# Attention scores of the second and third inner layers taken from row sums on VectorE instead of transposes and small matmuls on TensorE

### What is the reference?

```python
# x: (16, 512, 256), attn_w: (3, 512), W1: (3, 256, 1024), W2: (3, 1024, 256)
for l in range(3):
    si = x @ attn_w[l, :256]
    sj = x @ attn_w[l, 256:]
    scores = si[:, :, None] + sj[:, None, :] + attn_b[l]
    scores = jnp.where(scores >= 0, scores, 0.2 * scores)
    scores = jnp.where(mask, scores, -jnp.inf)
    attn = jax.nn.softmax(scores, axis=-1)
    agg = jnp.einsum('bij,bjd->bid', attn, x)
    h = layernorm(x + agg, g1[l], beta1[l])
    ff = jax.nn.gelu(h @ W1[l] + b1[l], approximate=False) @ W2[l] + b2[l]
    x = layernorm(h + ff, g2[l], beta2[l])      # = n * g2[l] + beta2[l]
```

### What does the change do?

For L1.1 and L1.2 the stages xT0, xT1 and s are gone from TensorE, with their copies out of PSUM on ScalarE and VectorE. In their place VectorE multiplies each normalized tile in HX by a row of score weights and sums along the row, once for each of the two score halves (stages sx0, sx1); the weights are g2 times attn_w, broadcast to all partitions, prepared once at the start together with the constants beta2 . attn_w, which go into the bias ab_sb. GpSimd's affine of x now waits until the scores of its half are made, and all of GpSimd's affine rows are issued as one 128x256 instruction for each tile, where it was one for each half (and one for four tiles where beta2 of the last layer is added to X1). The order in HALF is a new one throughout; only its lines around the two places are shown. Not shown: the loads of the weights, the counts that go with them, and the other lines of HALF.

```diff
--- before.py
+++ after.py
@@ -82,59 +82,58 @@
...
-        ("middle", "L1.0", "f210 f211"), ("ending", "L3", "xT0"), ("ending", "L2", "sum1"),
-        ("middle", "L1.1", "xT0"), ("middle", "L1.0", "f212"), ("ending", "L3", "v0"),
-        ("ending", "L2", "norm1"), ("middle", "L1.0", "f213"), ("ending", "L3", "xT1"),
-        ("middle", "L1.0", "xsum1 xnorm1 xa1"), ("ending", "L3", "load qk0"), ("middle", "L1.1", "xT1"),
-        ("ending", "L3", "sq0"), ("middle", "L1.1", "s bc"), ("ending", "L3", "sr0"), ("middle", "L1.1", "zs0"),
-        ("ending", "L3", "v1"), ("middle", "L1.1", "mx0 zs1 exp0 mx1"), ("ending", "L3", "qk1"),
...
+        ("ending", "L3", "xT0"), ("ending", "L2", "sum1"), ("middle", "L1.0", "xnorm0 f210 f211"),
+        ("middle", "L1.1", "sx0"), ("middle", "L1.0", "xa0"), ("ending", "L3", "v0"),
+        ("middle", "L1.0", "f212"), ("ending", "L2", "norm1"), ("middle", "L1.0", "f213"),
+        ("ending", "L3", "xT1"), ("middle", "L1.0", "xsum1"), ("ending", "L3", "load"),
+        ("middle", "L1.0", "xnorm1"), ("ending", "L3", "qk0"), ("middle", "L1.1", "sx1"),
+        ("ending", "L3", "sq0 sr0"), ("middle", "L1.0", "xa1"), ("middle", "L1.1", "bc zs0 mx0"),
...
+        ("middle", "L1.1", "f113"), ("ending", "L3", "sr5"), ("middle", "L1.1", "xsum0"),
+        ("ending", "L3", "uT17"), ("middle", "L1.1", "xnorm0 f210"),
+        ("ending", "L3", "ex21 uT18 ex22 uT19 ex23"), ("middle", "L1.1", "f211"), ("middle", "L1.2", "sx0"),
+        ("middle", "L1.1", "xa0"), ("ending", "L3", "sq6"), ("middle", "L1.1", "f212"),
+        ("ending", "L3", "uT20 ex24 sr6 uT21 ex25 uT22 ex26 uT23 ex27"), ("middle", "L1.1", "f213"),
+        ("ending", "L3", "sq7"), ("middle", "L1.1", "xsum1"),
+        ("ending", "L3", "pv2 uT24 ex28 pc2 sr7 uT25 ex29 uT26"), ("middle", "L1.1", "xnorm1"),
+        ("ending", "L3", "ex30 uT27 ex31 rr1 rt0 uT28"), ("middle", "L1.2", "sx1"),
+        ("ending", "L3", "uT29 uT30"), ("middle", "L1.1", "xa1"), ("ending", "L3", "uT31 rb0 rt1"),
+        ("middle", "L1.2", "bc"), ("ending", "L3", "rb1 hn0"), ("middle", "L1.2", "zs0"),
...
@@ -172,15 +171,15 @@
...
-        aw_sb = sb("aw_sb", [P, L, DC, 2])
+        aw_sb = sb("aw_sb", [P, DC, 2])
+        awr_sb = sb("awr_sb", [P, L - 1, 2, D])
-        g2t_sb = sb("g2t_sb", [P, L, DC])
-        beta2t_sb = sb("beta2t_sb", [P, L, DC])
...
@@ -233,6 +232,10 @@
         q_sb = [chunks(R[s][:]) for s in range(SLOTS)]
         k_sb = [chunks(X[s][:]) for s in range(SLOTS)]
 
+        def row_sums(s):
+
+            return top[s][:].rearrange("p t k -> p (t k)")[:, 0:2 * NT].rearrange("p (t k) -> p t k", k=2)
+
         def score_tile(s, n):
 
             place = n % (2 * NT)
@@ -265,7 +268,8 @@
 
         uses = [("xT L0", DC), ("v L0", NT), ("bc L0", 1), ("pT L0", NT)]
         for k in L1K:
-            uses += [(f"xT0 {k}", DC), (f"xT1 {k}", DC), (f"s {k}", 1), (f"bc {k}", 1), (f"pT {k}", NT)]
+            uses += [(f"xT0 {k}", DC), (f"xT1 {k}", DC), (f"s {k}", 1)] if k == L1K[0] else []
+            uses += [(f"bc {k}", 1), (f"pT {k}", NT)]
 
             uses += [(f"hT0 {k}", DC), (f"g0 {k}", 2 * FQ), (f"hT1 {k}", DC), (f"g0 {k}", FC - 2 * FQ), (f"g1 {k}", FC)]
...
@@ -310,6 +314,8 @@
+        row_summed = signal("row_summed", [(k, 2 * NT) for k in L1K[1:]])
+        scored = signal("scored", [(k, 2) for k in L1K[1:]])
@@ -384,10 +390,10 @@
...
@@ -505,13 +512,15 @@
 
             def affine(s, it, key, half, dst, gain, shift):
                 l = L1K.index(key[:4])
-                at = half_rows(half)
                 pool.wait_ge(normed.sems[s], normed.value(it, key, half))
-                pool.tensor_tensor(dst[:, at, :], HX[s][:, at, :], gain[:, l:l + 1, :].broadcast_to([P, HT, D]), ALU.mult)\
-                    .then_inc(affine_half.sems[s], 1)
+
+                for t in tiles(half):
+                    last = pool.tensor_tensor(dst[:, t, :], HX[s][:, t, :], gain[:, l, :], ALU.mult)
+                last.then_inc(affine_half.sems[s], 1)
                 pool.wait_ge(affine_half.sems[s], affine_half.value(it, key, half))
-                pool.tensor_tensor(dst[:, at, :], dst[:, at, :], shift[:, l:l + 1, :].broadcast_to([P, HT, D]), ALU.add)\
-                    .then_inc(affine_done.sems[s], 1)
+                for t in tiles(half):
+                    last = pool.tensor_tensor(dst[:, t, :], dst[:, t, :], shift[:, l, :], ALU.add)
+                last.then_inc(affine_done.sems[s], 1)
 
             def after_sum(half):
                 def stage(s, it, key):
@@ -542,10 +551,14 @@
                     if key == L1K[0] and half == 0:
                         pool.wait_ge(sent.sems[s], it.times(32, 32))
                         hold(pool, "gpsimd")
+
+                    pool.wait_ge(scored.sems[s], scored.value(it, L1K[L1K.index(key) + 1], half))
+                    hold(pool, "gpsimd")
                     affine(s, it, key + " x", half, X[s], g2_sb, beta2_sb)
                     if key == L1K[0] and half == 1:
-                        pool.tensor_tensor(X1[s][:], X1[s][:], beta2_sb[:, L - 1:L, :].broadcast_to([P, NT, D]), ALU.add)\
-                            .then_inc(x1_shifted.sems[s], 1)
+                        for t in range(NT):
+                            last = pool.tensor_tensor(X1[s][:, t, :], X1[s][:, t, :], beta2_sb[:, L - 1, :], ALU.add)
+                        last.then_inc(x1_shifted.sems[s], 1)
                 return stage
 
             def load_next(s, it, key):
@@ -589,11 +602,27 @@
                 else:
                     l = L1K.index(key)
                     dve.tensor_tensor(c1_sb[:, l], c1_sb[:, l], PT2[:, 1, l, 0:D], ALU.add).then_inc(folded[key], 1)
-                    dve.tensor_scalar(aw_sb[:, l, :, 0], aw_sb[:, l, :, 0], -1.0, None, ALU.mult).then_inc(folded[key], 1)
-                    dve.memset(ab_sb[:, l], 0.0).then_inc(folded[key], 1)
-                    dve.wait_ge(folded[key], 3)
-                    dve.tensor_scalar(ab_sb[:, l, :, 0], PT2[:, 1, 3, l:l + 1].broadcast_to([P, NT]), -1.0, None, ALU.mult)\
-                        .then_inc(folded[key], 1)
+                    bias = PT2[:, 1, 3, l:l + 1].broadcast_to([P, NT])
+                    if l == 0:
+                        dve.tensor_scalar(aw_sb[:, :, 0], aw_sb[:, :, 0], -1.0, None, ALU.mult).then_inc(folded[key], 1)
+                        dve.memset(ab_sb[:, l], 0.0).then_inc(folded[key], 1)
+                        dve.wait_ge(folded[key], 3)
+                        dve.tensor_scalar(ab_sb[:, l, :, 0], bias, -1.0, None, ALU.mult).then_inc(folded[key], 1)
+                    else:
+
+                        row = awr_sb[:, l - 1]
+                        shifts = PT2[:, 1, 3, 2 * P - 2 * l:2 * P - 2 * l + 2]
+                        dve.tensor_scalar(row[:, 0], row[:, 0], -1.0, None, ALU.mult).then_inc(folded[key], 1)
+                        dve.wait_ge(folded[key], 2)
+                        hold(dve)
+                        for k in range(2):
+                            dve.tensor_tensor_reduce(PT2[:, 2 + k, l - 1, :], row[:, k], beta2_sb[:, l - 1], 1.0, 0.0, ALU.mult, ALU.add,
+                                                     shifts[:, k:k + 1]).then_inc(folded[key], 1)
+                        dve.wait_ge(folded[key], 4)
+                        dve.tensor_tensor(row, row, g2_sb[:, l - 1:l].broadcast_to([P, 2, D]), ALU.mult).then_inc(folded[key], 1)
+                        dve.tensor_tensor(ab_sb[:, l, :, 0], shifts[:, 0:1].broadcast_to([P, NT]), bias, ALU.subtract)\
+                            .then_inc(folded[key], 1)
+                        dve.tensor_copy(ab_sb[:, l, :, 1], shifts[:, 1:2].broadcast_to([P, NT])).then_inc(folded[key], 1)
                     dve.wait_ge(folded[key], N_FOLDED[key])
 
             dve.wait_ge(consts, N_CONSTS)
@@ -622,12 +651,7 @@
                     u = Use(s, it, f"xT {key}" if half is None else f"xT{half} {key}", 1)
                     dve.wait_ge(u.filled, u.turn)
                     there, here = XT[s][:, 1, cols], u.bank[:, 0:cols.stop - cols.start]
-                    if key in L1K[1:]:
-                        l = L1K.index(key) - 1
-                        dve.tensor_scalar(there, here, g2t_sb[:, l, 1:2], beta2t_sb[:, l, 1:2], ALU.mult, ALU.add)\
-                            .then_inc(u.evacuated, 1)
-                    else:
-                        dve.tensor_copy(there, here).then_inc(u.evacuated, 1)
+                    dve.tensor_copy(there, here).then_inc(u.evacuated, 1)
                 return stage
 
             def scores_of_x(s, it, key):
@@ -635,6 +659,23 @@
                 dve.wait_ge(u.filled, u.turn)
                 dve.tensor_tensor(s12[s][:], u.bank[:, 0:NT * 2].rearrange("p (t k) -> p t k", k=2),
                                   ab_sb[:, L1K.index(key)], ALU.add).then_inc(u.evacuated, 1)
+
+            def scores_of_rows(half):
+                def stage(s, it, key):
+
+                    l = L1K.index(key)
```

(45 more changed lines are left out.)

### What does the profiler show before the change?

How to read it: one execution, slowest core, us unless ns; L and a number is a source line. 1 busy time by engine, 2 the same in 40 slices (tenths; PEclk the granted TensorE clock), 3 DMA queues, 4 the chain that set the end, 5 groups by cost and what they waited for, 6 DMA issues and landing times.

```text
span 3896.9 us, 60670 instructions
## 1 busy us (share of the span) xinstructions
PE 3453.9 (89%) x18816; PEld 2690.3 (69%) x18816; DVE 2408.7 (62%) x6661; ACT 2204.8 (57%) x4383; POOL 695.6 (18%) x684
## 2 busy tenths in 40 slices
PE   6789989898998989989898898989989899898976
PEld 5667767767777677777777677677767777677653
DVE  3366676666657566676666756566666666766554
ACT  2256556565564746556575564746646565565633
POOL 1211121121212111121121211112121121211110
PEclk8799999999999999999999999999999999999988
DMA  5000000000000000000000000000000000000000
GB/s 129 0 1 12 7 12 7 6 6 6 12 7 6 6 6 12 7 12 6 1 12 7 12 7 6 7 7 12 6 12 7 1 12 6 12 7 1 1 6 6
DMA packets 42354, 39.73 MB, mean 10 GB/s; under 512 B 10017, under 2 KB 40993, under 8 KB 42017
## 3 DMA queue, kind: packets, MB, share of 16 engines
q1 hardware_dynamic: 33568, 27.17, 2.4%
q0 software_dynamic: 8448, 8.39, 1.5%
HBM read 35.55 MB, written 8.39 MB: 11 GB/s over the span
## 4 chain that ended last, share of the span: by engine, by line
PE 48%; issue 33%; DVE 8%; ACT 5%; POOL 5%; DVEq 0%; DMA 0%; POOLq 0%; ACTq 0%; SPq 0%
PE acc L1188 7%; PE work L1174 7%; PE acc L1152 6%; PE work L1097 4%; PE acc L1223 4%; PE acc L1254 3%; POOL rstd L503 3%; PE acc L1235 3%; PE work L1203 2%; PE acc L1283 2%; PE work L1067 2%; PE work L1110 2%; ACT PT L1000 2%; PE work L1235 2%; PE work L1138 1%
## 5 line engine op out<-in xcount | busy, mean ns | idle before, releaser
L1174 PE MATMUL work<-XT,w_sb 128*128 128x256 f32 x3072 | 740.6, 389 | 79.6 <-ACT XT L972 60.9
L503 POOL TENSOR_TENSOR rstd<-var_eps,minus_half 128x2 f32<-128x2 f32 x320 | 233.5, 730 | 3027.9 <-DVE var_eps L727 3027.9
L1188 PE MATMUL acc<-w_sb,gT 128*128 128x256 f32 x3072 | 741.3, 389 | 0.0
L1174 PEld LDWEIGHTS work<-XT,w_sb 128*128 128x128 f32 x3072 | 565.6, 192 | 215.5 <-issue 60.1
L1188 PEld LDWEIGHTS acc<-w_sb,gT 128*128 128x128 f32 x3072 | 588.4, 196 | 101.2 <-issue 22.8
L982 ACT ACTIVATE gT<-work,b_sb 128x256 f32<-128x256 f32 x768 | 346.4, 473 | 227.0 <-PE work L1174 222.5
L1152 PE MATMUL acc<-X,PT 128*128 128x256 f32 x1536 | 359.8, 388 | 32.0 <-ACT PT L950 31.3
L1152 PEld LDWEIGHTS acc<-X,PT 128*128 128x128 f32 x1536 | 292.1, 194 | 86.9 <-issue 48.5
L711 DVE COPY PT<-work 128x512 f32<-128x512 f32 x160 | 110.2, 688 | 237.4 <-PE work L1138 234.7
L718 DVE BATCH_NORM_STATS2 stats<-R 128x6 f32<-128x256 f32 x640 | 240.9, 418 | 11.0
L1152 PE MATMUL acc<-V,PT 128*128 128x256 f32 x1024 | 234.7, 382 | 4.0 <-ACT PT L950 3.8
(11 more groups left out here) (146 smaller groups left out, 6015.0 us busy)
## 6 DMA issues: line engine op xcount, KB each, us to landing
HX<-in_x SPq DMA_DIRECT2D x16, 512.0 KB, 3.9
pos<-in_adj POOLq DMA_DIRECT2D x16, 512.0 KB, 5.5
out<-X SPq DMA_DIRECT2D x32, 256.0 KB, 2.1
w_sb<-in_L_gnn_W SPq DMA_DIRECT2D x6, 1024.0 KB, 7.9
g_sb<-in_L_gnn_g SPq DMA_DIRECT2D x6, 128.0 KB, 4.7
c_sb<-in_L_gnn_beta SPq DMA_DIRECT2D x3, 128.0 KB, 4.3
PT<-in_L_gnn_b SPq DMA_DIRECT2D x3, 128.0 KB, 5.5
beta_sb<-in_L_gnn_beta SPq DMA_DIRECT2D x1, 384.0 KB, 7.7
```

Source lines behind the costliest of these rows:

```text
L503: pool.tensor_tensor(rstd[s][:, half_rows(half)], var_eps[s][:, half_rows(half)], minus_half[:], ALU.pow)\
L1174: last = pe.matmul(u.bank[:, 0:HN], w1_sb[:, l, c, f * P:(f + 1) * P], XT[s][:, c, half * HN:(half + 1) * HN], start=(c == 0), stop=(c == ...
L1188: last = pe.matmul(acc[s][half][:, i, :], gT[s][:, f, i * P:(i + 1) * P], w2_sb[:, l, f, :], start=(f == 0 and i == 0), stop=(f == FC - 1) ...
```

### How fast was the old version?

| | before |
|---|---|
| median of 3 runs | 3895.77 us (3891.89 to 3896.2) |
| profiled execution, own time | 3898.82 us |
| its span | 3896.9 us |
| PE (TensorE matmul) busy | 3453.9 us, 89% |
| DVE (VectorE) busy | 2408.7 us, 62% |
| ACT (ScalarE) busy | 2204.8 us, 57% |
| POOL (GpSimd) busy | 695.6 us, 18% |
| mean granted TensorE clock | 0.946 of full speed |
| chain that ended last | PE 48%, issue 33%, DVE 8%, ACT 5%, POOL 5% |
| stretch 1900 to 1920 us | PE 12.93, DVE 17.12, ACT 8.02 us busy of 20 |
| stretch 1780 to 1800 us | PE 20.00, DVE 9.82, ACT 19.07 us busy of 20 |

### What did the forecast say?

The prediction took TensorE (PE 89% busy) as the bound: 90 to 100 us leave it, about four fifths reach the end, so 3,896 less 80 gives 3,815 us, between 3,770 and 3,875; chance of faster by over 0.2% 0.82.

### Did it help?

Run time went down by 2.2%.

The changed kernel takes 3811.99 us (median of four runs, 3797.81 to 3817.61) where the kernel before, timed beside it, takes 3895.98 us: a ratio of 0.9781, 95% interval 0.9767 to 0.9794, 84 us less. Its profiled execution has a span of 3813.8 us at a mean granted TensorE clock of 0.961.

What follows compares the result with a forecast made beforehand.

Steps and rivals of the forecast that it cites:

- TensorE's removed work: L1.1 and L1.2, 32 times: eight transposes and the score matmuls leave TensorE, which loses about 90 to 100 us.
- priced at 28 us: Transposes of L1.1 and L1.2: four hold TensorE's stream 0.44 us, so 32 times eight are 28 us.
- About four fifths of the removed time reach the end: Whole kernel: about four fifths of TensorE's removed time shortens the end, 80 us off 3,896.
- The sums were priced at 4.0 us: VectorE, L1.1 and L1.2: eight row sums each time, 4.0 us, about 3 us net of two copies, 95 to 100 in all.
- far from a limit: VectorE over the whole kernel: brought to 2,505 us, still far below TensorE's 3,360.
- The strongest case to the other side: Row sums before L3's work in VectorE's queue, TensorE waiting: 98 plus 10 us on path, about 3,910 us; chance slower 0.11.
- without effect on the end: GpSimd over the whole kernel: more, shorter instructions, at 18% busy, do not move the end time.

### Why the prediction of 3,815 us was right in the time, and where its steps were not

The forecast was 3,815 us (3,770 to 3,875), from 90 to 100 us less work on TensorE, of which four fifths were to reach the end. Measured: 3811.99 us against 3895.98.

**The main cause.** The new scores take TensorE out of the way from one layer to the next. With the new order and GpSimd's rows by halves in both, the kernel took 3937.93 us with the old scores and 3791.19 us with the new: 147 us less. The change as made also contains a new order in which the stages are issued, which alone made the old scores 42 us slower (3895.98 to 3937.93), and the tile-by-tile rows on GpSimd, which cost 21 us (3791.19 to 3811.99): -147 + 42 + 21 is the measured -84. The 147 us belong to the new scores as a whole, with the wait of GpSimd's affine rows for them. In the profiles of these two kernels TensorE is idle for the same time (484.8 and 483.5 us) and busy for 152 us less: 112 us are the removed matmuls and transposes, the other 40 us are the same matmuls done faster, which goes with a higher granted clock (0.950 and 0.970).

**TensorE's removed work: somewhat too small, and wrong in what it is worth.** The forecast priced it at 90 to 100 us; the two groups of matmuls and transposes shrank by 113 us. Most of the difference is the transposes, priced at 28 us from one place where four of them held the stream for 0.44 us; their group shrank by 38.8 us. But with as much work put back on TensorE unread, nobody waiting for its results, the kernel was only 34 us slower than the change (3845.56), because half of it filled idle time. The old scores in the same order took 92 us more than that (3937.93), although their GpSimd rows were the faster ones, by halves; if the 21 us of those rows simply add, the distance is 147 less 34, 113 us, an estimate. It is not the time of TensorE's instructions. Between the two profiled executions 44 us of it are idle time, among it TensorE waiting 61.0 us for the normalized rows (14.8 in the change) and 25.5 us for the copies out of PSUM, and 40 us are busy time for as many matmuls, as large as the difference in clock loss, one minus the mean granted clock, times the span (197 us against 158). The copies on ScalarE and VectorE differ as well. These parts were not run apart.

**"About four fifths of the removed time reach the end": near in the sum, not in the mechanism.** 84 of 113 us arrived, three quarters. They are made up otherwise: 113 us removed, 16 us more from TensorE's other instructions, 46 us lost to more idle time. In the old order, adjusted only where it had to be, the new scores gained 19 us, not 80: TensorE's busy time fell by 100 us and its idle time rose by 80. The rest came only through the new order, 63 us better (3875.24 to 3811.99), mainly because TensorE waits 84 us less for copies ahead of the first feed-forward matmuls and the value matmuls; the forecast gave the order no term of its own.

**VectorE: priced too high, and valued too low.** The sums were priced at 4.0 us for each layer and graph, 129 us in all, and 95 to 100 us net of what is removed; VectorE's total rose by 51.4 us. The price added 422 and 82 ns for each sum, but a sum starts every 0.35 us and its read-out runs beside the next one, so that sums and read-outs took 93.7 us. Other instructions got shorter, the norms into X from 524 to 432 ns (23 us) and L2's masked maximum from 1126 to 879 ns (16 us), and others longer, by 32 us: the masked maxima of L0 and L1, and the leaky ReLU and the negated maximum behind the masked maxima. The forecast called VectorE far from a limit, yet its work costs: with the sums over 8 columns instead of 256, which gives wrong scores but takes only 63 us of them away, the kernel was 42 us faster (3769.82). The strongest case to the other side, that the row sums stand in front of L3's work on VectorE, is not what was seen: with the short sums TensorE's waits for L3's keys and masked minima were as long (43.9 and 25.4 us) as in the change (44.4 and 23.4 us).

**GpSimd "without effect on the end": wrong.** At 20% busy it moved the time in both directions: back to two tiles for each instruction gained 21 us, and letting its affine rows run beside the row sums cost 46 us.

**The clock, and the luck.** The clock was not in the sum. The mean granted clock rose from 0.946 to 0.961, 61 us less full-speed time lost, part of it while idle: TensorE's instructions other than the removed ones took only 16 us less. That the forecast missed by 3 us is luck. Removed work priced 18 us too low, 16 us of faster other work and 46 us of more waits, which hold what the new order and the GpSimd rows did, happen to add up to near the 80 us that it named.

### What carries over to other kernels?

Here taking a short stage off the busiest engine was worth more than its own duration (147 us for 112 us of TensorE's busy time) with an order fitted to it, and worth little (19 us) in the old order: change both, and measure each alone before crediting either. An engine's busy share does not tell whether its timing matters; GpSimd at 20% made VectorE's row sums 80 us longer, VectorE's total 51 us and the kernel 46 us, merely by running at the wrong moment. To learn what an engine's time is worth, put the removed work back unread: the part that fills idle time shows at once (98 us of work cost 34 us here). Durations of one instruction don't add up where the trace shows them overlapping.

### What did the runs show of the hardware?

**GpSimd and VectorE block each other.** All row sums (two inputs from SBUF) of the kernel in which GpSimd's affine rows no longer wait for the scores, by line (duration min/median/max):

```profile
L669 DVE CUSTOM_DVE_ANT_0 T<-HX,awr_sb x256: 409/930/991, 104.8 to 3642.9; 128x256 f32<-128x256 f32 x128
```

In the changed kernel, the same 256 instructions took 414 to 427 ns. The median of 930 ns instead of 421 is a row sum plus 509 ns, most of a 730 ns GpSimd instruction. The clearest case is in the changed kernel with GpSimd's rows by halves again, where the addition to X1 is one instruction for four tiles (start us, length us):

```profile
113.98 2.79 POOL L558 TENSOR_TENSOR X<-X,beta_sb 128x1024 f32<-128x1024 f32 x1
...
114.50 2.82 DVE L690 CUSTOM_DVE_ANT_0 T<-T,pos 128x512 f32<-128x512 f32 x1
...
118.60 0.68 DVE L690 CUSTOM_DVE_ANT_0 T<-T,pos 128x512 f32<-128x512 f32 x1
```

The masked maximum on VectorE, 0.68 us long a little later, took 2.82 us and ended 0.55 us after GpSimd's instruction. It was held until GpSimd was done; at half speed throughout it would have taken 1.4 us, by an estimate from the 0.68 us. That agrees with the Trainium skill, "SBUF — State Buffer", section "SBUF: two separate sides", that the port pair of the two engines is "an exclusive lock, not a bandwidth split" and that a VectorE operation with two SBUF inputs takes part in it, against a GpSimd operation that reads SBUF.

The block goes the other way too, and pieces are held more often than a whole. The addition to X1 as one instruction took 2349 ns in the kernel before (2344 to 2354 ns in all sixteen; at the first of them VectorE ran nothing), and 2801 ns in the changed kernel when put back to one; as four, it took 1189 ns each, 4.76 us in all, in the changed kernel:

```profile
L560 POOL TENSOR_TENSOR X<-X,beta_sb x64: 1164/1172/1246, 115.1 to 3535.4; 128x256 f32<-128x256 f32 x64
```

Other 128x256 instructions of GpSimd took 728 ns, and these same four took 801 ns each in the kernel without the wait, where they run beside other work. Cut into pieces, GpSimd's work can lose its turn between any two of them; that this is all of what lengthened these four was not tested apart.

**Kernels that do the same matmuls differ mostly by the clock.** The change with GpSimd's rows by halves and as made differ by 30 us of TensorE's busy time and 6 us of its idle time; clock loss is 113 against 149 us. What in the GpSimd rows moves the clock was not found.
